# First scores straight from float32 in an attention and expert kernel, with another deal of the shared expert's work

### Which function is being tuned?

```python
x = x + attention(layernorm(x), ctx, ctx, adj, mask)   # softmax((QK^T)/4 + adj, masked) V, then Wo
hidden = layernorm(x)
scores = softmax(hidden @ gate_w.T).T                  # 16 experts x 2048 tokens
weight, idx = top_k(scores, 256)
g, u = hidden[idx] @ Wg.T, hidden[idx] @ Wu.T          # per expert, 256 -> 1024
eo = (gelu(g) * u) @ Wd.T * weight
out = zeros.at[idx].add(eo) + (gelu(hidden @ Sg.T) * (hidden @ Su.T)) @ Sd.T
return x + out
```

### Which lines change?

The first group's 16 units no longer use bf16 stacks. ScalarE writes q and k of the first 128 columns as float32 into the places of the first stacks, and each score is one float32 product of 16 rows. The units come in pairs of heads that lie 32 rows apart. The groups of heads are interleaved accordingly (`head`, `unit`). Selectors, `sk` and `sq` jobs and the low parts on VectorE go; GpSimd makes all stored parts, and VectorE builds the mask tiles of the first batch. Beside that, the ring of scores grows from 13 to 15, the shared expert's weights and inputs are split sooner, more of its quarters lie at "outputs", "probs" and in each round, the pieces of expert 1 load sooner, and the down parts of expert 0 and the one-hot of expert 2 are made ahead of expert 0.

```diff
-SP_RING = 13
+SP_RING = 15
-WARM = {"start": 15}
-BY_TENSOR = 2
-START = [(-15, "xT", 0, "act", 4), (-15, "xT", 1, "act", 5), (-13, "k", 0, "act", 3), (-11, "q", 0, "act", 6),
-         (-10, "sk", 0, "act", 3), (-9, "sk", 1, "act", 4), (-8, "q", 1, "dve", 0), (-7, "sq", 0, "act", 5),
-         (-6, "sq", 1, "act", 6)]
-START_LATER = [(4, "k", 1, "dve"), (6, "v", 0, "dve"), (8, "v", 1, "dve"), (11, "v", 2, "dve"), (14, "v", 3, "dve")]
+WARM = {"probs": 3, "first group": 1, "start": 15}
+START = [(-15, "xT", 0, "act", 4), (-15, "xT", 1, "act", 5), (-13, "k", 0, "act", 3), (-11, "q", 0, "act", 6)]
+START_LATER = [(1, "q", 1, "dve"), (3, "k", 1, "dve"), (5, "v", 0, "dve"), (7, "v", 1, "dve"), (9, "v", 2, "dve"), (11, "v", 3, "dve")]
...
+        first_qk = [t[0][:, 0:2, :].rearrange("p a s -> p (a s)").bitcast(F32) for t in (qs, ks)]
...
-        SHARED_WEIGHTS = [UNITS - 10, UNITS + 2]
-        SHARED_X = [UNITS - 4, UNITS + 6]
+        SHARED_WEIGHTS = [UNITS - 34, UNITS - 30]
+        SHARED_X = [UNITS - 26, UNITS - 22]
...
-        points = [("summed", 3), ("divided", 3), ("turned_out", 3), ("outputs", 15), ("normed", 3), ("logits", 9)]
-        points += [(n, 9) for n in range(ROUNDS)] + [("ties", 9), ("order", 6), ("turned", 24)]
+        points = [("summed", 3), ("divided", 3), ("turned_out", 3), ("outputs", 24), ("normed", 3), ("logits", 9), ("probs", 3)]
+        points += [(n, 10) for n in range(ROUNDS)] + [("ties", 9), ("order", 6), ("turned", 24)]
...
+        def head(g, j):
+            return 8 * (g // 2) + g % 2 + 2 * j
+        def unit(h, qt):
+            return 8 * (h // 2) + 2 * qt + h % 2 if h < 4 else 4 * h + qt
...
                     store_parts(0, 1)
                     store_parts(0, 0)
-                    for G in range(2):
-                        load_qk(G)
+                    load_qk(1)
...
             for b in range(B):
+                if b == B - 2:
+                    for j in range(PIECES):
+                        sp.wait_ge(s_wlo, j + 1)
+                        load(1, j)
                 sp.wait_ge(s_sadd, QT * (b + 1))
                 sp.dma_start(out_v[:, QT * b:QT * b + QT, :], x1[:, QT * b:QT * b + QT, :]).then_inc(s_out, 16)
-            for j in range(PIECES):
-                sp.wait_ge(s_wlo, j + 1)
-                load(1, j)
...
                 if s == -1:
-                    for qt in range(2):
-                        build_am(0, qt)
-                    for k in range(2, 4):
+                    for k in (1, 0, 2, 3):
                         split(0, k)
...
-                    act.activation(parts[n][:, 0, :], m[:, :], ACT.Identity, bias=bias, scale=scale).then_inc(s_high0, 1)
-                    i = act.activation(q32[n][:, :], m[:, :], ACT.Identity, bias=bias, scale=scale)
+                    for at in range(0, S, S if n else S // 2):
+                        i = act.activation(first_qk[n][:, at:at + (S if n else S // 2)], m[:, at:at + (S if n else S // 2)],
+                                           ACT.Identity, bias=bias, scale=scale)
+                        if n == 0 and at == 0:
+                            i.then_inc(s_q0, 1)
...
+            act.wait_ge(s_up, 8 * B)
+            for j in range(2):
+                down_high(0, 0, j)
...
-                if s == -11:
-                    first_low_parts("k")
-                if s == -9:
-                    first_low_parts("q")
-                    first_am(2)
+                if s in (-11, -10, -9):
+                    first_am(s + 11)
                 if s == 0:
                     dve.wait_ge(s_setup, 4)
-                if s == 3:
+                if s == 2:
                     first_am(3)
...
-                if s == 1:
-                    empty(job["q", 0, 1])
...
+                if s == 4:
+                    empty(job["q", 0, 1])
...
+            one_hot(2)
             empty_until(end_of["routed"])
             take_routes(1)
             gathered_low(0)
-            empty_until(end_of["rest"])
+            for j in range(2):
+                empty_until(end_of["routed"] + 4 * j + 4)
+                down_low(0, j)
...
+                if G == 0:
+                    h, qt = head_of(u), tile_of(u)
+                    if u == 0:
+                        wait_job(pe, "k", 0, 0)
+                        pe.wait_ge(s_q0, 1)
+                    if u == QT:
+                        wait_job(pe, "q", 0, 0)
+                    if u % 2 == 0 and u:
+                        pe.wait_ge(s_added, u - 1)
+                    pe.matmul(ps_s[u % 3][:, :], first_qk[0][32 * h:32 * h + DH, P * qt:P * qt + P], first_qk[1][32 * h:32 * h + DH, :],
+                              start=True, stop=True).then_inc(s_score, 1)
+                    return
...
             for s in range(FIRST, LAST):
+                if s == 4:
+                    wait_job(pe, "q", 0, 0)
+                if 4 <= s <= 8:
+                    keep_warm(WARM["first group"], ps_u)
                 scores_until(s)
...
             i.then_inc(s_ptokT, 1)
+            shared_quarters("probs")
+            keep_warm(WARM["probs"])
             for n in range(ROUNDS):
```

More of the change, by code:

```diff
@@ L33 @@
 Q_PART = [0, 0, 0, 1, 1, 2]
-K_PART = [0, 1, 2, 0, 1, 0]
 PAIR_RUNS = [(0, 3), (3, 5), (5, 6)]
@@ L209, in build @@
         am = [am0, sb("am1", [P, QT, S], F32, att)]
-        qs = [sb(f"qs{i}", [96, 4, S], BF16, att) for i in range(QK_RING)]
-        ks = [sb(f"ks{i}", [96, 4, S], BF16, att) for i in range(QK_RING)]
+        qs = [sb(f"qs{i}", [P if i == 0 else 96, 4, S], BF16, att) for i in range(QK_RING)]
+        ks = [sb(f"ks{i}", [P if i == 0 else 96, 4, S], BF16, att) for i in range(QK_RING)]
+        first_qk = [t[0][:, 0:2, :].rearrange("p a s -> p (a s)").bitcast(F32) for t in (qs, ks)]
         va = [va0, sb("va1", [P, QT, H, 32], F32, att)]
@@ L241, in build @@
             chosen = sb("chosen", [P, 2 * P], F32, shr)
-        w_hi = [None, [sb(f"w_hi1_{j}", [P, PIECE], F32R) for j in range(PIECES)]]
+        d_hi = [[sb(f"d_hi0_{j}", [P, PIECE], F32R) for j in range(2)]]
+        w_hi = [None, [sb("w_hi1_0", [P, PIECE], F32R)]]
+        d_lo = [[sb(f"d_lo0_{j}", [P, PIECE], F32R) for j in range(2)]]
+        w_hi[1] += [sb(f"w_hi1_{j}", [P, PIECE], F32R) for j in range(1, PIECES)]
         w_lo = [None, [sb(f"w_lo1_{j}", [P, PIECE], F32R) for j in range(PIECES)]]
-        d_hi = [[sb(f"d_hi{i}_{j}", [P, PIECE], F32R) for j in range(2)] for i in range(2)]
-        d_lo = [[sb(f"d_lo{i}_{j}", [P, PIECE], F32R) for j in range(2)] for i in range(2)]
+        d_hi.append([sb(f"d_hi1_{j}", [P, PIECE], F32R) for j in range(2)])
+        d_lo.append([sb(f"d_lo1_{j}", [P, PIECE], F32R) for j in range(2)])
         gl = [sb(f"gl{i}", [P, C], F32) for i in range(2)]
@@ L406, in build @@
         s_am0 = sem("first_am_by_vector")
-        s_sel = sem("selectors_ready")
         s_bqk = sem("qk_bias_in")
@@ L423, in build @@
         s_bqs = sem("scaled_query_bias")
-        s_high0 = sem("first_high_parts_ready")
-        s_parts0 = sem("first_low_parts_ready")
+        s_q0 = sem("first_queries_ready")
         s_parts = sem("parts_ready")
@@ L493, in parts_made, with head_of, tile_of @@
         def parts_made(eng, n):
-            eng.wait_ge(*((s_parts0, 4 - 2 * n) if n < 2 else (s_parts, n - 1)))
+            eng.wait_ge(s_parts, (2, 1)[n] if n < 2 else n + 1)
+        def head(g, j):
+            return 8 * (g // 2) + g % 2 + 2 * j
+        def unit(h, qt):
+            return 8 * (h // 2) + 2 * qt + h % 2 if h < 4 else 4 * h + qt
+        def head_of(u):
+            return 2 * (u // 8) + u % 2 if u < 16 else u // 4
+        def tile_of(u):
+            return u % 8 // 2 if u < 16 else u % 4
         def mask_place(b, qt):
@@ L503, in mask_place @@
             return mk[n % 2], s_mask[n % 2], 16 * (n // 2 + 1)
-        selectors = [t[:, :].bitcast(BF16)[:, 0:3 * BY_TENSOR * 6 * DH].rearrange("p (k h c d) -> p k h c d", k=3, h=BY_TENSOR, d=DH)
-                     for t in (sp[SP_RING - 4], sp[SP_RING - 3])]
         def bank(j):
@@ L533, in load_mask @@
                 if b:
-                    sp.wait_ge(s_am, QT * b + qt - 3)
+                    n = QT * b + qt - 2
+                    sp.wait_ge(*((s_am0, n - 1) if n < 4 else (s_am, n - 3)))
                 to, signal, _ = mask_place(b, qt)
@@ L552, in load_qk @@
                     sp.wait_ge(s_score, 16 * (G - QK_RING + 1))
-                lo_h = 0 if G else BY_TENSOR
-                sp.dma_start(qs[G % QK_RING][:, lo_h:4, :], q_d[b, 4 * g + lo_h:4 * g + 4].rearrange("h k d t -> (k d) h t")).then_inc(s_qkin[G % QK_RING], 16)
+                heads = slice(head(g, 0), head(g, 3) + 1, 2)
+                sp.dma_start(qs[G % QK_RING][0:96, :, :], q_d[b, heads].rearrange("h k d t -> (k d) h t")).then_inc(s_qkin[G % QK_RING], 16)
                 for lo, hi in PAIR_RUNS:
-                    src = k_d[b, 4 * g + lo_h:4 * g + 4, 0:hi - lo].rearrange("h k d t -> (k d) h t")
```

(71 more changed lines are left out.)

### What does the profiler show before the change?

One profiled execution on the slowest core, in us unless ns is written; L12 is line 12 of the kernel. 1 busy time (PEld: TensorE's weight loads), 2 busy tenths in 40 slices (PEclk: granted clock), 3 DMA queues, 4 the chain that ended last, 5 costly groups with the idle time before them and its releaser, 6 DMA issues.

```text
span 739.6 us, 14847 instructions
## 1 busy us (share of the span) xinstructions
PE 704.5 (95%) x5234; PEld 565.4 (76%) x5234; DVE 600.8 (81%) x1432; ACT 491.2 (66%) x828; POOL 241.9 (33%) x235
## 2 busy tenths in 40 slices
PE   7789999999999999998899998999999999999994
PEld 5455665656665666665677788999999999999994
DVE  4888998899789898985789729888888888888752
ACT  3688898878887898893421126666666666666641
POOL 7429607270445500024101211333333333333322
PEclk9999999999999999999999999999999999999997
DMA  7683555242452314000600147777777767777522
GB/s 259 193 227 107 150 157 133 76 132 55 138 147 65 76 41 129 30 1 1 199 30 1 44 167 221 208 204 204 205 204 207 202 200 199 199 200 204 166 43 28
DMA packets 78380, 100.80 MB, mean 136 GB/s; under 512 B 5744, under 2 KB 55280, under 8 KB 78320
## 3 DMA queue, kind: packets, MB, share of 16 engines
q1 hardware_dynamic: 72176, 91.65, 41.6%
q0 software_dynamic: 6144, 8.39, 6.5%
HBM read 82.20 MB, written 17.83 MB: 135 GB/s over the span
## 4 chain that ended last, share of the span: by engine, by line
PE 73%; DVE 12%; ACT 6%; issue 5%; POOL 1%; DMA 1%; SPq 1%; DVEq 0%; POOLq 0%; ACTq 0%
PE ps_t L1352 8%; PE ps_t L1442 7%; PE ps_t L1444 7%; PE ps_t L1443 7%; PE ps_u L1363 6%; PE ps_s L1335 5%; PE ps_s L1557 4%; PE ps_s L1556 4%; PE ps_s L1558 4%; ACT sp L823 3%; PE ps_m L1352 3%; PE ps_u L1444 2%; PE ps_u L1442 2%; PE ps_u L1443 2%; DVE sp L997 2%
## 5 line engine op out<-in xcount | busy, mean ns | idle before, releaser
L823 ACT ACTIVATE sp<-sp,mn 128x512 f32<-128x512 f32 x256 | 181.5, 723 | 40.1 <-DVE mn L997 39.3
L997 DVE CUSTOM_DVE_ANT_0 sp<-ps_s,am 128x512 f32<-128x512 f32 x256 | 172.0, 685 | 26.8 <-PE ps_s L1335 26.0
L1352 PEld LDWEIGHTS ps_t<-ident,sp 128*128 128x128 f32 x776 | 91.9, 141 | 54.6 <-issue 20.7
L1352 PE MATMUL ps_t<-ident,sp 128*128 128x128 f32 x776 | 117.8, 276 | 2.9 <-DVE pt L1005 1.1
L1442 PE MATMUL ps_t<-x_hi,w_hi 128*128 128x256 f32 x384 | 111.4, 290 | 0.8 <-DVE x L1105 0.5
L1444 PE MATMUL ps_t<-x_hi,w_lo 128*128 128x256 f32 x384 | 108.9, 284 | 0.0
L1443 PE MATMUL ps_t<-x_lo,w_hi 128*128 128x256 f32 x384 | 108.9, 284 | 0.0
L794 POOL DMA_INDIRECT xg<-xn_rows,idx x32 | 40.4, 1262 | 208.0 <-DVE wt L1265 203.1
L1335 PE MATMUL ps_s<-ks,qs 96*128 96x512 bf16 x256 | 97.4, 382 | 3.7 <-DMA ks<-k_parts 1.9
L963 ACT ACTIVATE gl<-ps_t 128x256 f32<-128x256 f32 x96 | 36.9, 384 | 78.1 <-PE ps_t L1444 77.1
L368 DVE TENSOR_TENSOR w_lo<-raw,w_hi 128x1024 fp32r<-128x1024 f32 x64 | 77.9, 1218 | 0.0
(11 more groups left out here) (260 smaller groups left out, 1545.9 us busy)
## 6 DMA issues: line engine op xcount, KB each, us to landing
raw<-in_WgT SPq DMA_DIRECT2D x32, 512.0 KB, 3.8
raw<-in_WuT SPq DMA_DIRECT2D x32, 512.0 KB, 3.8
wd<-in_WdT SPq DMA_DIRECT2D x32, 512.0 KB, 4.3
q_stacks<-parts SPq DMA_DIRECT2D x48, 128.0 KB
qs<-q_stacks SPq DMA_DIRECT2D x15, 384.0 KB, 4.5
mk<-in_mask SPq DMA_DIRECT2D x14, 256.0 KB, 5.8
k_parts<-parts SPq DMA_DIRECT2D x24, 128.0 KB
am<-in_adj SPq DMA_DIRECT2D x3, 1024.0 KB, 7.5
```

The costliest lines, as they stand in the source:

```text
L823: act.activation(sp[u % SP_RING][:, :], sp[u % SP_RING][:, :], ACT.Exp, bias=mn[:, u % SP_RING:u % SP_RING + 1], scale=-1.0).then_inc(s_ex ...
L997: dve.tensor_tensor_reduce(sp[u % SP_RING][:, :], ps_s[u % 3][:, :], am[b % 2][:, qt, :], 1.0, LARGEST, ALU.add, ALU.min, mn[:, u % SP_RIN ...
L1352: i = pe.transpose(turn_bank[s][:, P * qt:P * qt + P], sp[(4 * h + qt) % SP_RING][:, P * kt:P * kt + P], ident[:, :])
```

### How fast was the old version?

| what | value |
|---|---|
| median of 3 runs | 742.24 us (739.91 to 742.6) |
| profiled execution | 741.64 us, span 739.6 us |
| TensorE busy | 704.5 us, 95% of the span |
| VectorE busy | 600.8 us, 81% |
| ScalarE busy | 491.2 us, 66% |
| TensorE busy in 22 to 30 us, 30 to 40 us, 40 to 50 us | 5.33, 8.58, 8.57 us |
| TensorE busy in 60 to 80 us | 20.00 us |
| TensorE busy in 350 to 370 us | 16.16 us, granted clock 0.91 |
| VectorE busy in 420 to 430 us, 430 to 440 us | 3.73, 2.14 us |
| TensorE busy in 440 to 450 us | 7.40 us, granted clock 0.89 |
| one score product of a unit (bf16, 96 rows, 512 columns) | 0.38 us |
| two float32 products of 512 columns (a projection) | 1.73 us |

### What happened to the run time?

The kernel needs nearly the same time, 0.23% less.

The changed kernel takes 739.94 us (median of 20 runs, 737.45 to 742.11), the kernel before 741.57 us beside it (20 runs): a ratio of 0.9977, 95% interval 0.9967 to 0.9987. It is faster by 0.23%, about 1.7 us; 731.5 us was forecast. The profiled execution has a span of 738.2 us against 739.6 us.

The account below looks back on a forecast made before the run. The three changed places were taken as bound by something other than TensorE, which fills the middle. Gains of 4.5 + 2 + 4 = 10.5 us gave 731.5 us, 8 times in 10 between 726 and 738.

Parts of the forecast that it names:

- 4.5 us gained at the start: Start of the kernel: dropping low parts, selector products and a store and load for 16 units brings unit 21 4.5 us sooner.
- 2 us at the token choice: Token choice: 27 passes move ahead of the routing, but many TensorE-bound rounds only grow; 2 us gained.
- 4 us at expert 0: Expert 0, 17.0 us held by VectorE: 4.5 us of its work moves under the shared products, pieces load sooner; 4 us gained.
- the units begin near 15 us: Start: unit 0 needs only k, half of q and three mask tiles, so near 15 us instead of 20.52.
- unit 21 would be at 41 us: End of the start, from where TensorE is busy without gaps: unit 21 near 41 us instead of 45.68.
- a stall near unit 5: Start: VectorE waits near unit 5 for GpSimd's two splits, to about 22 us.
- the stored parts of unit 16: Start: unit 16 waits for the stored parts, near 33 to 35 us.
- the float32 pairs overlap: Start: the 4.5 us gain wants the two products of a pair, on different rows, to overlap.
- the way to the other side that the prediction named: Start: float32 pairs do not overlap, 16 units cost about 7.7 us more, ending at 743 us; slower was given 0.04.

### Why the prediction failed by size: the start gave nothing, and a term was missing

The forecast was 731.5 us out of 4.5 us gained at the start, 2 us at the token choice and 4 us at expert 0; the kernel took 739.94 us instead of 741.57 (ratio 0.9977, 0.9967 to 0.9987). The main cause of this small gain is that the gain at expert 0, 4.6 us, is nearly eaten by two losses: the new start costs about 2.4 us (with the old start put back and all else kept the kernel took 738.26 us, ratio 0.9945), and the sooner splits of the shared expert's inputs cost about 2.3 us (with these alone eight units later it took 737.08 us, ratio 0.9946). Each of these three figures is good to 1.5 to 2.0 us. What remains is about the gain at the token choice, 2.4 us by the traces. A small slip stands beside them: 10.5 us off the 742.24 us that stood before the forecast make 731.7 us, not 731.5.

**The start: the step that failed.** 4.5 us of gain were forecast, and about 2.4 us of loss were measured. The prediction said that float32 scores let the units begin near 15 us and that unit 21 would be at 41 us instead of 45.68, and on the way it named a stall near unit 5 for GpSimd's first two splits (its steps that make three bf16 parts of a q or k) and the stored parts of unit 16. It put nothing for the roots of the next batch's layer norm, which stand behind the third and fourth split on GpSimd, and nothing for VectorE operations that run slower beside the splits. Unit 21 came at 47.69 us. The beginning came true (unit 0 at 15.57 instead of 20.52 us), and the float32 pairs overlap, so that the way to the other side that the prediction named did not happen. Two float32 products in other rows (four records) take 1.13 us together, two of full height 1.98 us (timeline of TensorE after, 10 to 46 us):

```profile
13.62 1.13 PE L1327 MATMUL ps_s<-ks,qs 16*128 16x512 f32 x4 [0.66 <-ACT qs L845]
14.68 1.98 PE L1396 MATMUL ps_m<-xlnT,w_q 128*128 128x512 f32 x4
```

But the lead of 4.95 us at unit 0 was down to 2.65 us at unit 5 and to 2.15 us at unit 12 (31.88 against 34.03 us). From unit 0 to unit 5 VectorE waited only once, for 0.67 us; it emptied one projection more than before, and the addition for a mask tile took 1.52 us while GpSimd was splitting (timeline of VectorE after, 14 to 47 us),

```profile
17.53 1.52 DVE L1027 TENSOR_TENSOR am<-sp,am 128x512 f32<-128x512 f32 x1
```

where it had taken 0.69 us (before, 10 to 37 us):

```profile
23.47 0.69 DVE L1026 TENSOR_TENSOR am<-sp,am 128x512 f32<-128x512 f32 x1
```

TensorE was fuller too: its records fill 18.56 of the 20 us from 10 to 30 us, against 15.07 before. Then came the roots. GpSimd now made all four sets of stored parts instead of two, and the last two, as before, ahead of the roots (timeline of GpSimd after, 0 to 50 us):

```profile
27.59 0.61 POOL L692 CAST parts<-q 128x512 bf16<-128x512 f32 x1 [6.82 <-DMA q_stacks<-parts]
...
33.91 1.16 POOL L695 TENSOR_TENSOR parts<-q,parts 128x512 bf16<-128x512 f32 x1
35.03 0.23 POOL L681 TENSOR_SCALAR rs<-mv 128x4 f32<-128x4 f32 x1
35.34 1.04 POOL L682 TENSOR_TENSOR rs<-rs,half 128x4 f32<-128x4 f32 x1
```

VectorE had finished unit 12 at 32.57 us and waited for these roots until 36.42 us; unit 13 came 1.42 us later than before. The kernel before had hardly waited there (timeline of VectorE before, 10 to 37 us):

```profile
35.01 0.16 DVE L1031 TENSOR_TENSOR rs<-rs 128x4 f32<-128x4 f32 x1 [0.28 <-POOL rs L682]
```

So the roots came 1.41 us later, and VectorE was ready for them 2.16 us sooner: most of the wait is the lead itself, held up at a step that the new start did not bring forward. The third split began only at 27.59 us (25.36 before), after GpSimd had idled for 6.82 us until a store of the earlier parts was done (the first of its rows above; 7.89 us before). TensorE, out of work behind it, idled for 4.45 us, and its clock fell (0.83 granted in 40 to 50 us): four transposes took 1.11 us and then 1.06 us, later again 0.60 us.

```profile
40.71 1.11 PE L1352 MATMUL ps_t<-ident,sp 128*128 128x128 f32 x4 [4.45 <-ACT sp L818]
...
42.04 1.06 PE L1352 MATMUL ps_t<-ident,sp 128*128 128x128 f32 x4
...
44.83 0.60 PE L1352 MATMUL ps_t<-ident,sp 128*128 128x128 f32 x4
```

Unit 24 was 2.0 us late, and this stayed to unit 230. With GpSimd's statistics step put between its third and fourth split, and nothing else, the wait was gone, and the kernel took 737.58 us (ratio 0.9938). So the order on GpSimd is shown as a cause. It is not the whole: in its trace that kernel still reaches unit 24 only 0.45 us sooner than the kernel before. What remains for the missing 4 us of the forecast is TensorE's fuller start and the VectorE operations that GpSimd's splits stretch; how they share it was not tested.

TensorE's clock has a part too. It fell at different places in different traces, even where the start is the same code (the second to fourth row):

| kernel | unit 12, us | VectorE's wait for the roots, us | unit 24, us | granted clock in 22 to 30, 30 to 40, 40 to 50 us |
|---|---|---|---|---|
| before | 34.03 | 0.28 | 50.48 | 1.00, 1.00, 1.00 |
| changed | 31.88 | 3.85 | 52.49 | 1.00, 1.00, 0.83 |
| shared inputs' splits later | 35.44 | none | 52.27 | 0.81, 0.81, 1.00 |
| part at expert 0 undone | 34.33 | 1.2 | 51.39 | 0.79, 1.00, 1.00 |
| old start put back | 34.94 | 0.2 | 51.31 | 1.00, 0.83, 1.00 |
| roots between third and fourth split | 32.73 | none | 50.03 | 1.00, 1.00, 1.00 |

In the third row the clock fell early, the lead was gone at unit 12, and unit 24 was as late without any wait for the roots. So the wait and the clock are two ways to lose the lead, and the 0.45 us above are less than the 1.1 us by which traces of one start differ. How much of the 2.4 us is the clock was not tested.

**A term that was missing.** The prediction did not price the sooner splits of the shared expert's inputs. Their low parts on GpSimd (2.37 us each) met the layer norm's operations on VectorE, which took 1.59 and 2.40 us instead of 0.16 and 0.41 us and ended with GpSimd's, and VectorE gates the units there (from 301 to 316 us its trace shows no wait, and from 301 to 320 us TensorE waited 2.5 us for its mask operations): 3.45 us lost between units 230 and 255. The run that only moved these splits had 0.16 and 0.41 us again and gained 2.3 us; behind unit 238, where the splits now stood, it gave back 1.85 of the 3.4 us won before. The Trainium skill, page "SBUF — State Buffer", section "Who interferes with whom", says that a VectorE operation in a mode that uses two ports, or with two inputs in SBUF against a GpSimd operation that reads SBUF, competes with GpSimd for one shared port pair, and that the later one is fully blocked until the other ends. The trace agrees: the VectorE operations began second and ended with GpSimd's, at 307.36 and 307.34 us, and at 313.59 and 313.43 us. In which mode the second ran, no view shows.

**The token choice: right in size, in part by luck.** From the last unit to the first product of expert 0 the prediction wanted 2 us, and 2.4 us came (108.56 to 106.15 us). As it said, the rounds grew, and the routing shrank by more: from the copy of the probabilities to that of the ranks it took 52.06 instead of 48.04 us, from there to expert 0 25.97 instead of 31.94 us. This comes from the two traces; the deal was not run alone, and part of the gain can come from the shared weights that were ready sooner. The size also hangs on TensorE's clock, which the prediction did not count here: the changed kernel's trace has a granted clock of 0.91 in 390 to 410 us, and the kernel before one of 0.91 in 345 to 365 us. In the traces of two kernels with the same code in this stretch (the one with only the shared inputs' splits moved, and one with only GpSimd's statistics step ahead of its third split) the clock stayed at 1.00, and the stretch took 104.57 and 104.58 us.

**Expert 0: right in time, its working only in part.** 4 us were forecast, for two low parts of 1.13 us, a one-hot of 2.20 us and the loads that leave it; the traces give 4.4 us, and with this part alone undone the kernel took 744.81 us (ratio 1.0039), 4.6 us more and above the kernel before. But of the two low parts only one stood inside expert 0, which ended at 453.24 us; the second came behind it (timeline of VectorE before, 434 to 472 us):

```profile
453.43 1.22 DVE L1290 TENSOR_TENSOR d_lo<-wd,d_hi 128x1024 fp32r<-128x1024 f32 x1
```

So 3.3 us of VectorE's work left, not 4.5. What the prediction did not count is the clock: before, TensorE's records fill 14.07 of the 17.0 us at a granted clock of 0.90; after, all of 12.7 us at 1.00. About 2.9 us of the gain are idle time of TensorE and 1.4 us are shorter records.

**What stays open.** The moves of GpSimd's statistics step and of the shared inputs' splits gain 2.7 and 2.3 us alone and together no more than either (737.68 us), which is only just outside the noise. A wait of 1.37 us for the next batch's context appears in the trace of both, behind stores that now come later; that this explains all of the missing sum was not shown.

### What carries over to other kernels?

When work moves to an engine that was idle, look at what that engine does next in its order and who waits for it: here a 1.3 us step behind the third and fourth split held VectorE for 3.85 us. A lead lasts only to the first step that the change does not bring forward. When a helper's operation is moved to an earlier time, look at which operations of VectorE stand at that time, since a 2.4 us GpSimd operation can turn a 0.16 us one into 1.6 us. A lead at the first unit is worth only what is left of it where the bound engine is full. And one trace is one execution: compare the granted clock stretch by stretch before two traces are subtracted.

### What did the runs show of the hardware that was not expected?

TensorE's clock fell in the new start even where no idle time over 0.9 us stood ahead of the fall, from 10 us on. In the kernel with only the shared inputs' splits moved, TensorE's records fill 7.22 of the 8 us from 22 to 30 us, many of them products of 16 rows, and the granted clock is 0.81 (windows: us, busy time and records of TensorE, its weight loads, VectorE, ScalarE and GpSimd, granted clock, DMA share, GB/s):

```profile
22.00:30.00 8.00, 7.22 (x30) 4.38 (x30) 6.59 (x19) 4.19 (x7) 2.47 (x4) 0.81 0.53 157
30.00:40.00 10.00, 9.82 (x48) 6.09 (x44) 6.58 (x23) 5.46 (x9) 5.78 (x7) 0.81 0.81 236
```

A pair of scores that took 1.13 us takes 2.08 us there, so TensorE ran at 1.2 instead of 2.4 GHz for part of the stretch (timeline, 10 to 50 us):

```profile
25.07 1.13 PE L1327 MATMUL ps_s<-ks,qs 16*128 16x512 f32 x4 [0.78 <-DVE mn L998]
...
29.07 2.08 PE L1327 MATMUL ps_s<-ks,qs 16*128 16x512 f32 x4
```

Before the change TensorE was busy for only 5.33 us in the same 8 us and kept a clock of 1.00. But the changed kernel, with the same products and 7.21 us busy in these 8 us, kept 1.00 there as well, and with the old start put back the clock fell to 0.83 in 30 to 40 us: so neither the fuller stretch nor the new products bring the fall in every execution. Why it fell was not tested. The stretching by GpSimd is also not tied to large VectorE operations: in one round of the token choice an operation of 128x3 took 2.31 us instead of 0.16 us (timeline of VectorE after, 325 to 445 us), while GpSimd ran a low part from 387.94 to 390.33 us.

```profile
388.05 2.31 DVE L1194 TENSOR_TENSOR cand<-theta,bits 128x3 int32<-128x3 int32 x1
```
